# Ten node blocks and the index set-up ahead of the rounds, copies of x spread out, and no filler matmul ahead of the later turns

## Chip, core and metric
One Trainium2 chip, one core of it. The metric is the device time of one execution in microseconds (us). The engines are PE (TensorE, matmuls; PEld is its weight load), DVE (VectorE), ACT (ScalarE), POOL (GpSimd) and SP (SyncE); ACTq and SPq are the instruction queues of ACT and SP when they issue transfers.

## What is computed
A graph attention layer with residual and layer norm, over N = 100000 nodes of 128 features and E = 50000 edges sorted by their destination. Cut to what matters:

```python
h = (x @ W_node).reshape(N, 4, 32)
e = (edge_attr @ W_edge).reshape(-1, 4, 32)
score = s_src[src] + s_dst[dst] + sum(e * a_e)        # s_src = h . a_src, s_dst = h . a_dst
score = where(score >= 0, score, 0.2 * score)
alpha = segment_softmax(score, dst)
agg = segment_sum(alpha[..., None] * h[src], dst)     # deg = edges per node
out = agg / maximum(deg, 1)
return layernorm(x + out)
```

## The kernel before
The edges are cut into 391 tiles of 128 edges. 32 tiles make a group (13 groups, the last with 7), and two tiles make a pair, so a group has 16 pairs. The nodes are cut into 196 blocks of 512 rows, called quads in the code; `load_x` fetches two of them with one transfer into one of four buffers of `x_buf`.

Every engine runs an order that is written out by hand, and semaphores join them.

- **Set-up.** SP loads the first indices, weights and edge features, then all indices. DVE and PE turn the indices into columns in a chain of small steps (`early_ends`, `early_carry`, `early_columns`, `early_spans`, `early_hots`, `early_extras` on PE, with DVE work between them). At its end DVE signals `early_done`. POOL gathers the rows of x for the source and the destination of group 0 as soon as the first 128 index rows are turned (`src_ready`), and those of groups 1 and 2 only after `early_done`.
- **Rounds 0 to 3.** Round `i` has 16 slots. In slot `s` PE turns pair `s` of group `i` (`turn`, and `turn_own` for the destination rows in groups 0 to 2) and projects it (`project`). In the same slots it works off the quads: `q_turn(n)` transposes the four row blocks of quad n, ACT copies them out (`q_copy`), and `q_dot` multiplies them by a 96-wide weight, which gives the destination scores of every node. A table, `QUADS`, says which quads belong to which slot. From round 2 on, the slot also expands, scans and turns back the pair of group `i-2` (`expand`, DVE's scan, `back`), and its two tiles become ready for POOL (`z_full`).
- **Copies of x into y.** The result is collected in the DRAM tensor `y`. It starts as a copy of x, made by ten transfers of 5000 KB that ACT issues in its own order, one in each of slots 0 to 9 of round 0. POOL's first write to `y` waits for all ten (`y_done`).
- **Look-up stage.** After round 3, PE and DVE run 65 units of `spread`, `hot` and `look_up` for the destination scores, beside group 2's `expand` and `back`.
- **Later rounds**, `i` from 4 to 14. A slot holds `expand` of the next pair of group `i-2`, `look_up`, `spread`, `back`, `turn` of the next pair of group `i`, and `project`. `turn` begins here with `busy(bank)`: a matmul of the identity with itself, 384 columns wide, into the bank that the transposes behind it overwrite. Its result is never read. The same `busy` stands ahead of the 65 `spread`s of the look-up stage and stays there.
- **Writes and gathers on POOL.** For each block of 8 tiles POOL issues 8 indirect writes into `y` (from tile 96 on with addition), signals `landed` for the block before, and gathers the rows for the ring cells that this frees. The ring holds 192 cells. The last gathers are issued with 23 blocks of writes still to go.
- **Layer norm.** 25 chunks of 4096 rows (the last 1696) run through four buffers: SP loads a chunk from `y` once POOL has landed enough blocks and the chunk four before has been stored, DVE makes the statistics, ACT and DVE scale the rows, ACT issues the store. DVE and ACT come to chunk 0 only behind their last work of round 14.

The last chunk's load stands in SP's order behind the chunk that waits for POOL's very last block.

Of the kernel before, what the change touches and what calls it, by code (L numbers as in the profile page):

```python
# [17 lines left out]
def gnn_residual_layernorm(nc, x, src, dst, edge_attr, w_node, w_edge, attn, out):  # L18
# [29 lines left out]
    XB = 4  # L48
# [36 lines left out]

    ROUND_QUADS = (32, 48, 56, NS - 136)
    QUADS = []
    for a, n in zip((0, 32, 80, 136), ROUND_QUADS):
        for s in range(16):
            QUADS.append(list(range(a + n * s // 16, a + n * (s + 1) // 16)))  # L90
    SLOT_OF = {n: i for i, q in enumerate(QUADS) for n in q}
    assert len(SLOT_OF) == NS

    with ExitStack() as ctx:
# [341 lines left out]
        def _(sp):  # L436
# [46 lines left out]
            for c in range(XB, NS // 2):  # L483
                while nh < NH and SLOT_OF[2 * (c - XB) + 1] >= EH // 2 * (nh - 1):
                    load_edges(nh)
                    nh += 1
                load_x(c)
# [80 lines left out]
        def _(pe):  # L568
# [54 lines left out]

            early_steps = {1: early_ends, 2: early_carry, 3: early_columns, 5: early_spans, 7: early_hots, 9: early_extras}

            def q_turn(n):
# [32 lines left out]
            def busy(bank):  # L659
                pe.matmul(bank[:, 0:3 * P].rearrange("p (k e) -> p k e", k=3), ident[:],  # L660
                          ident[:].unsqueeze(1).to_broadcast([P, 3, P]), start=True, stop=True)
# [39 lines left out]
            def turn(g, m):  # L701
# [12 lines left out]
                elif k >= 1:  # L714
                    pe.wait_ge(xT_full, k)
                if k >= MIXED:
                    busy(bank)
                for u, t in enumerate(tiles):
# [90 lines left out]
            pe.wait_ge(pool_id, 1)  # L809
            early_0()  # L810
            for i in range(KG + 1):
                a, s_, b = i, i - 1, i - 2
                for s in range(16):
# [12 lines left out]
                    project(a, s)  # L826
                    if i == 0 and s in early_steps:
                        early_steps[s]()
                if b >= 0:
# [55 lines left out]
        def _(act):  # L885
# [81 lines left out]

            piece = N // 10
            for i in range(KG + 1):
                a, s_, b = i, i - 1, i - 2  # L970
                for s in range(16):
                    quads = QUADS[16 * i + s]
                    if s_ >= 0 and s == 8:
                        exps(s_)
                    if i == 0 and s < 10:
                        act.dma_start(y[s * piece:(s + 1) * piece, :].rearrange("(p r) f -> p r f", p=125),
                                      x[s * piece:(s + 1) * piece, :].rearrange("(p r) f -> p r f", p=125)
                                      ).then_inc(y_done, 16)
# [470 lines left out]
```

## Time and profile before

| | |
|---|---|
| median of 3 runs | 1596.35 us (1591.98 to 1598.17) |
| profiled execution, its own time | 1598.02 us |
| span of the profiled execution | 1596.2 us |
| PE busy | 985.6 us (62%) |
| POOL busy | 1030.2 us (65%) |
| DVE and ACT busy | 759.3 and 753.9 us (48% and 47%) |
| mean granted PE clock | 0.814 |

The span runs from the first to the last instruction; the rest of the execution's time lies around it. Busy shares are averages over stages with different limits, so each stage is read by itself. The granted clock is a share of 2.4 GHz; a value between 0.5 and 1 in a stretch means that PE was at 1.2 GHz for a part of it.

### The profile page before, as it was taken

Reading aid. Unit: us, or ns where it says so; the run is one execution under the profiler, and the core shown is the slowest. Engines: PE = TensorE matmul, PEld = TensorE weight load, DVE = VectorE, ACT = ScalarE, POOL = GpSimd, SP = SyncE. Lnnn points to the kernel's source line nnn. Section 1 sums busy time; section 2 is a strip of 40 time slices with the busy share of each in tenths; the row PEclk is TensorE's granted clock in tenths of the full one; section 3 lists DMA queues with packets and bytes.
Section 4 is the critical chain, followed back from the end, with each engine's and each line's share of the span. In section 5 each row is a group of like instructions: output and inputs, shape, how many; then the busy total and the mean of one; then the engine's idle time right before and its main releaser. Section 6 shows DMA issues by size and latency. Waiting matters only on the chain.

```text
span 1596.2 us, 23048 instructions
## 1 busy us (share of the span) xinstructions
PE 985.6 (62%) x7371; PEld 872.1 (55%) x7371; DVE 759.3 (48%) x2436; ACT 753.9 (47%) x2211; POOL 1030.2 (65%) x892
## 2 busy tenths in 40 slices
PE   0634389999999977788889889988774000000000
PEld 0533389999999756577777777777653000000000
DVE  3220000123333355446666656666667787777720
ACT  0211135555555300035555555556545987887721
POOL 4740577744777777755888888878888866775000
PEclk9866689999999999999999989999955555555555
DMA  9999986656667311113344334335455999999710
GB/s 266 322 342 350 338 235 201 193 176 190 189 206 212 100 53 52 52 52 52 57 55 70 55 54 72 52 65 102 37 122 106 309 372 374 375 366 352 300 56 35
DMA packets 149198, 278.20 MB, mean 174 GB/s; under 512 B 67220, under 2 KB 107704, under 8 KB 142032
## 3 DMA queue, kind: packets, MB, share of 16 engines
q1 hardware_dynamic: 83476, 116.75, 22.4%
q0 software_dynamic: 61136, 57.60, 20.9%
q10 hardware_dynamic: 4470, 102.40, 16.9%
q8 instruction: 62, 1.02, 0.3%
q14 instruction: 54, 0.44, 0.1%
HBM read 199.85 MB, written 128.02 MB: 205 GB/s over the span
## 4 chain that ended last, share of the span: by engine, by line
PE 51%; DMA 16%; DVE 14%; another core or an unknown queue 5%; issue 5%; ACT 5%; POOL 1%; SPq 0%; DVEq 0%; ACTq 0%
PE proj L645 11%; PE turned L660 6%; PE look L696 4%; PE mix L793 4%; PE proj L747 4%; DMA x_buf<-y 4%; DVE st L1393 4%; PE mix L796 3%; PE look L634 3%; PE mix L634 3%; DMA looked<-y 2%; DMA out_dram<-looked 2%; DMA ring<-in_x_dram,dst_col 2%; PE look L676 2%
## 5 line engine op out<-in xcount | busy, mean ns | idle before, releaser
L555 POOL DMA_INDIRECT y<-ring,put_col x295 | 463.8, 1572 | 148.2 <-issue 91.2
L527 POOL DMA_INDIRECT ring<-in_x_dram,src_col x391 | 378.3, 967 | 202.9 <-issue 118.5
L645 PE MATMUL proj<-w_wide,s_add 128*128 128x96 f32 x1568 | 210.9, 280 | 1.2 <-ACT looked L953 1.2
L645 PEld LDWEIGHTS proj<-w_wide,s_add 128*128 128x128 f32 x1568 | 199.4, 199 | 2.6 <-issue 2.2
L1322 DVE TENSOR_TENSOR_SCAN work<-decays,work,mix 128x256 f32<-128x256 f32 x195 | 143.9, 738 | 107.8 <-ACT decays L924 99.8
L894 ACT ACTIVATE work<-turned 128x384 f32<-128x384 f32 x195 | 95.8, 491 | 166.6 <-PE turned L720 163.3
L660 PE MATMUL turned<-ident 128*128 128x384 f32 x394 | 173.3, 523 | 0.0
L923 ACT ACTIVATE decays<-wm 128x2 f32<-128x2 f32 x196 | 40.3, 206 | 240.2 <-PE mix L796 239.0
L1198 DVE TENSOR_SCALAR work<-look,p_f 128x256 f32<-128x256 f32 x132 | 63.6, 482 | 147.7 <-PE look L676 145.3
L551 POOL DMA_INDIRECT y<-ring,put_col x96 | 93.9, 978 | 59.7 <-DVE ring L1332 34.1
L793 PE MATMUL mix<-ident,wm 128*128 128x128 f32 x391 | 87.4, 309 | 70.8 <-DVE ring L1310 33.4
L747 PE MATMUL proj<-w_all,work 128*128 128x132 f32 x782 | 125.6, 284 | 0.0
L932 ACT ACTIVATE ring<-mix,inv_deg 128x128 f32<-128x128 f32 x295 | 92.4, 364 | 67.0 <-PE mix L804 66.1
L909 ACT ACTIVATE ring<-proj 128x256 f32<-128x256 f32 x196 | 75.2, 384 | 95.8 <-PE proj L754 85.4
L1029 ACT ACTIVATE ring<-ring,nbias,rstd 128x128 f32<-128x128 f32 x300 | 117.8, 478 | 5.0 <-ACT looked L1029 2.5
L532 POOL DMA_INDIRECT ring<-in_x_dram,dst_col x96 | 92.0, 958 | 29.2 <-issue 28.9
L719 PE MATMUL turned<-ident,ring 128*128 128x128 f32 x391 | 78.6, 284 | 46.5 <-DMA ring<-in_x_dram,src_col 46.5
L747 PEld LDWEIGHTS proj<-w_all,work 128*128 128x128 f32 x782 | 106.6, 196 | 0.2
L719 PEld LDWEIGHTS turned<-ident,ring 128*128 128x128 f32 x391 | 55.0, 150 | 91.3 <-DMA ring<-in_x_dram,src_col 47.2
L696 PE MATMUL look<-looked,work 128*128 x656 | 93.4, 266 | 13.2 <-issue 10.0
L945 ACT ACTIVATE s_add<-look 128x512 f32<-128x512 f32 x98 | 58.6, 598 | 90.5 <-PE look L634 90.5
L696 PEld LDWEIGHTS look<-looked,work 128*128 128x128 f32 x656 | 87.7, 194 | 21.4 <-issue 21.3
(257 smaller groups left out, 2110.7 us busy)
## 6 DMA issues: line engine op xcount, KB each, us to landing
y<-in_x_dram ACTq DMA_DIRECT2D x10, 5000.0 KB, 35.2
x_buf<-in_x_dram SPq DMA_DIRECT2D x97, 512.0 KB
ring<-y SPq DMA_DIRECT2D x12, 2048.0 KB, 13.2
out_dram<-ring ACTq DMA_DIRECT2D x12, 2048.0 KB, 12.7
ef<-in_edge_attr_dram SPq DMA_DIRECT2D x24, 512.0 KB
x_buf<-y SPq DMA_DIRECT2D x6, 2048.0 KB
looked<-y SPq DMA_DIRECT2D x6, 2048.0 KB, 12.1
out_dram<-x_buf ACTq DMA_DIRECT2D x6, 2048.0 KB
```

What stands on the lines that cost most here:

```text
L527: nc.gpsimd.indirect_dma_start(ring[:, cell(t), :], None, x, bass.IndirectOffsetOnAxis(ap=src_col[:, t:t + 1], axis=0)).then_inc(got[cell( ...
L555: nc.gpsimd.indirect_dma_start(y, bass.IndirectOffsetOnAxis(ap=put_col[:, t:t + 1], axis=0), ring[:, cell(t), :], None, compute_op=ALU.add ...
L634: ins = pe.transpose(q_bank[n % 2][:, u * P:u * P + rows], x_buf[0:rows, c % XB, 4 * (n % 2) + u, :], ident[0:rows, 0:rows])
L645: ins = pe.matmul(q_psum[0:rows, a:a + WQ], q_work[n % 2][:, u * P:u * P + rows], w_wide[:], start=True, stop=True)
L660: pe.matmul(bank[:, 0:3 * P].rearrange("p (k e) -> p k e", k=3), ident[:], ident[:].unsqueeze(1).to_broadcast([P, 3, P]), start=True, stop ...
L696: ins = pe.matmul(look_at(o)[:, a:a + WIN * H], lo_hot[j % 2][:, u * P:(u + 1) * P], q_all[:, bass.ds(base, WIN), :].rearrange("p k h -> p ...
L719: pe.transpose(bank[:, u * P:(u + 1) * P], ring[:, cell(t), :], ident[:])
L747: pe.matmul(bank[:, u * HW:(u + 1) * HW], xT[b][:, u * P:(u + 1) * P], w_all[:], start=(u == 0), stop=False, skip_group_check=True)
L793: pe.transpose(bank[:, (2 + u) * P:(3 + u) * P], wm[g % 2][:, RR + 2 * m + u:RR + 2 * m + u + 1].to_broadcast([P, P]), ident[:])
L894: act.activation(xT[b], bank[:, 0:3 * P], ACT.Copy).then_inc(xT_full, 1)
L1029: act.activation(row, row, ACT.Identity, scale=rstd[b][0:n, r:r + 1], bias=nbias[b][0:n, r:r + 1]).then_inc(norm_act, 1)
L1322: dve.tensor_tensor_scan(zT[b][:, 0:n * P], decay[b][:, 0:n * P], mix_of(k)[:, 0:n * P], initial, ALU.mult, ALU.add).then_inc(scan_full, 1)
```

## The change
Four things are edited.

1. The first ten quads leave the slots and are worked off ahead of round 0, on PE interleaved with the six set-up steps, which leave the slots as well. On ACT the ten copies out of PSUM stand ahead of everything else.
2. The other 186 quads are spread 40, 52, 52 and 42 over rounds 0 to 3; before it was 32, 48, 56 and 60.
3. The ten copies of x into y are issued in every second slot: eight in round 0, two in slots 0 and 2 of round 1.
4. `turn` no longer calls `busy` in the later rounds (132 calls of two PE records each). The 65 calls in `spread` stay.

```diff
+    FIRST = 10
-    ROUND_QUADS = (32, 48, 56, NS - 136)
+    ROUND_QUADS = (40, 52, 52, NS - 154)
     QUADS = []
-    for a, n in zip((0, 32, 80, 136), ROUND_QUADS):
+    for a, n in zip((10, 50, 102, 154), ROUND_QUADS):
...
-                while nh < NH and SLOT_OF[2 * (c - XB) + 1] >= EH // 2 * (nh - 1):
+                while nh < NH and SLOT_OF.get(2 * (c - XB) + 1, 0) >= EH // 2 * (nh - 1):
...
-            early_steps = {1: early_ends, 2: early_carry, 3: early_columns, 5: early_spans, 7: early_hots, 9: early_extras}
...
-                if k >= MIXED:
-                    busy(bank)
...
             early_0()
+            q_quads([0, 1])
+            early_ends()
+            q_quads([2])
+            early_carry()
+            q_quads([3])
+            early_columns()
+            q_quads([4, 5])
+            early_spans()
+            q_quads([6, 7])
+            early_hots()
+            q_quads([8, 9])
+            early_extras()
...
-                    if i == 0 and s in early_steps:
-                        early_steps[s]()
...
             piece = N // 10
+            q_quads(range(FIRST))
...
-                    if i == 0 and s < 10:
-                        act.dma_start(y[s * piece:(s + 1) * piece, :].rearrange("(p r) f -> p r f", p=125),
-                                      x[s * piece:(s + 1) * piece, :].rearrange("(p r) f -> p r f", p=125)
+                    v = 8 * i + s // 2
+                    if s % 2 == 0 and v < 10:
+                        act.dma_start(y[v * piece:(v + 1) * piece, :].rearrange("(p r) f -> p r f", p=125),
+                                      x[v * piece:(v + 1) * piece, :].rearrange("(p r) f -> p r f", p=125)
```

PE's order before, at the end of slot 0 and through slot 1 of round 0 (`look` and `mix1` are the two banks into which quads are turned; the row that writes `stage` is `early_ends`):

```order
L754 MATMUL proj0<-w_edg,work 128x2x4
L719 MATMUL turned0<-ident,ring 128x128 x2
L720 MATMUL turned0<-ident,ef 128x128
L729 MATMUL turned1<-ident,ring 128x128 x2
L634 MATMUL look<-ident,x_buf 128x128 x4
L645 MATMUL proj1<-w_wide,s_add 128x96 x4
L634 MATMUL mix1<-ident,x_buf 128x128 x4
L645 MATMUL proj1<-w_wide,s_add 128x96 x4
L747 MATMUL proj0<-w_all,work 128x132 x2
L752 MATMUL proj0<-w_dst,work 128x4 x2
L754 MATMUL proj0<-w_edg,work 128x2x4
L577 MATMUL stage<-ident,ring 1x128 x4
```

And now, from PE's first instruction of the index set-up on:

```order
L572 MATMUL mix0<-ident,ring 128x128
L573 MATMUL mix0<-ident,ring 128x128
L633 MATMUL look<-ident,x_buf 128x128 x4
L633 MATMUL mix1<-ident,x_buf 128x128 x4
L644 MATMUL proj1<-w_wide,s_add 128x96 x4
L578 MATMUL stage<-ident,ring 1x128 x4
L633 MATMUL look<-ident,x_buf 128x128 x4
L644 MATMUL proj1<-w_wide,s_add 128x96 x4
L584 MATMUL mix0<-ident,ring 128x1 x4
```

`early_ends` (now line 578) has two quads ahead of it and no turned pair. No instruction of PE before the tenth quad now needs a gathered row.

ACT's order before, from its start:

```order
L976 DMA y<-in_x_dram 80x16000
L894 ACT_TABLE_LOAD
L894 ACTIVATE work<-turned0 128x384
L902 ACTIVATE work<-turned1 128x256
L945 ACTIVATE s_add<-look 128x512
```

And now, at the last two of the ten quads and behind them:

```order
L952 ACTIVATE s_add<-look 128x512
L952 ACTIVATE s_add<-mix1 128x512
L985 DMA y<-in_x_dram 80x16000
L901 ACTIVATE work<-turned0 128x384
L909 ACTIVATE work<-turned1 128x256
```

The first copy of x was ACT's first instruction and waited for nothing; it now stands behind the copies of ten quads.

PE's order in one slot of a later round, before and then now (`work` ahead of `L660` is the scanned pair, `L660` is `busy`):

```order
L793 MATMUL mix1<-ident,wm0 128x128 x2
L796 MATMUL mix1<-ident,ring 128x128 x2
L694 ISA
L696 MATMUL look<-looked,work 128x32
L694 ISA
L696 MATMUL look<-looked,work 128x32
L676 MATMUL look<-ident,lo_col 128x128 x2
L804 MATMUL mix0<-ident,work 128x128 x2
L660 MATMUL turned1<-ident 128x384
L719 MATMUL turned1<-ident,ring 128x128 x2
L720 MATMUL turned1<-ident,ef 128x128
L747 MATMUL proj0<-w_all,work 128x132 x2
```

```order
L790 MATMUL mix1<-ident,wm0 128x128 x2
L793 MATMUL mix1<-ident,ring 128x128 x2
L693 ISA
L695 MATMUL look<-looked,work 128x32
L693 ISA
L695 MATMUL look<-looked,work 128x32
L675 MATMUL look<-ident,lo_col 128x128 x2
L801 MATMUL mix0<-ident,work 128x128 x2
L716 MATMUL turned1<-ident,ring 128x128 x2
L717 MATMUL turned1<-ident,ef 128x128
L744 MATMUL proj0<-w_all,work 128x132 x2
```

Only the matmul is gone; the order of the others stands.

## Rows read from the trace of the kernel before

**Rows 1.** The page: the span, and PE's granted clock in 40 slices.

```profile
span 1596.2 us, 23048 instructions
PEclk9866689999999999999999989999955555555555
```

**Rows 2.** Busy time by stretch: PE, PEld, DVE, ACT, POOL, clock, DMA share, GB/s.

```profile
61.00:212.00 151.00, 55.77 (x368) 52.02 (x368) 17.91 (x45) 19.44 (x49) 64.70 (x69) 0.65 1.00 340
...
434.00:545.00 111.00, 109.42 (x992) 107.86 (x991) 36.34 (x93) 59.49 (x151) 84.29 (x88) 1.00 0.65 193
...
780.00:1124.00 344.00, 307.84 (x2264) 262.91 (x2262) 218.27 (x516) 196.52 (x680) 278.78 (x215) 0.97 0.41 66
...
1222.00:1496.00 274.00, 0.48 (x1) 0.18 (x1) 215.05 (x1052) 221.22 (x574) 182.13 (x117) 0.50 1.01 339
```

**Rows 3.** Order of time at the start, ACT's, SP's and DVE's: start, us, instruction [idle before].

```profile
0.75 0.62 ACTq L976 DMA_DIRECT2D y<-in_x_dram  x1
...
4.65 16.27 SPq L445 DMA_DIRECT2D x_buf<-in_x_dram  x1
...
19.59 0.23 DVE L1075 CAST ring<-ring 128x128 f32<-128x128 int32 x1 [17.47 <-DMA ring<-in_dst_dram]
```

**Rows 4.** Order of time, DVE and POOL: the index chain and POOL's wait for it.

```profile
26.34 0.43 DVE L1093 CAST ring<-ring 128x384 f32<-128x384 int32 x1 [2.28 <-DMA ring<-in_dst_dram]
...
108.16 0.57 DVE L1143 CAST ring<-stage 128x391 int32<-128x391 f32 x1 [41.19 <-PE mix L604]
...
155.87 0.74 DVE L1174 COPY ring<-mix 128x97 f32<-128x97 f32 x4 [36.75 <-PE mix L611]
...
169.26 0.95 POOL L527 DMA_INDIRECT ring<-in_x_dram,src_col  x1 [65.89 <-DVEq L1191]
```

**Rows 5.** PE's waits from 61 to 231 us, and ACT's second and tenth copy of x.

```profile
PE look L634 <- DMA x_buf<-in_x_dram: 57.2, 4, 31.2
...
44.82 0.50 ACTq L976 DMA_DIRECT2D y<-in_x_dram  x1
...
160.01 0.50 ACTq L976 DMA_DIRECT2D y<-in_x_dram  x1
```

**Rows 6.** Order of time on ACT: two slots with two quads each, two neighbouring quads.

```profile
226.40 0.38 ACT L909 ACTIVATE ring<-proj 128x256 f32<-128x256 f32 x1 [1.32 <-PE proj L754]
...
230.65 0.39 ACT L909 ACTIVATE ring<-proj 128x256 f32<-128x256 f32 x1 [1.31 <-PE proj L754]
...
271.69 0.60 ACT L945 ACTIVATE s_add<-mix 128x512 f32<-128x512 f32 x1
272.99 0.60 ACT L945 ACTIVATE s_add<-look 128x512 f32<-128x512 f32 x1 [0.70 <-PE look L634]
```

**Rows 7.** Order of time on POOL: first write, last gather ahead of tile 96, its write.

```profile
330.14 1.00 POOL L551 DMA_INDIRECT y<-ring,put_col  x1 [0.30 <-issue]
...
704.81 0.95 POOL L527 DMA_INDIRECT ring<-in_x_dram,src_col  x1 [0.30 <-issue]
732.42 1.64 POOL L555 DMA_INDIRECT y<-ring,put_col  x1 [26.66 <-ACT ring L932]
```

**Rows 8.** Groups by line, 780 to 1124 us: count | busy, mean ns | idle before.

```profile
L660 PE MATMUL turned<-ident 128*128 128x384 f32 x190 | 80.1, 504 | 0.0
...
L793 PE MATMUL mix<-ident,wm 128*128 128x128 f32 x190 | 39.3, 289 | 23.9 <-DVE ring L1310 23.9
```

**Rows 9.** Busy time by stretch, PE alone, at a round's end: PE busy, clock, DMA.

```profile
1005.00:1009.00 4.00, 2.13 (x17) 1.00 0.44 40
1009.00:1013.00 4.00, 3.79 (x16) 0.61 0.36 32
```

**Rows 10.** Order of time on DVE and SP: the layer norm's first statistics, last loads.

```profile
1222.36 6.26 DVE L1393 BATCH_NORM_STATS2 st<-x_buf 128x6 f32<-128x128 f32 x32
...
1471.82 17.17 SPq L506 DMA_DIRECT2D ring<-y  x2
1496.33 0.27 SPq L506 DMA_DIRECT2D x_buf<-y  x1
```

More of the change, by code:

```diff
@@ L91, in gnn_residual_layernorm @@
     SLOT_OF = {n: i for i, q in enumerate(QUADS) for n in q}
-    assert len(SLOT_OF) == NS
+    assert len(SLOT_OF) == NS - FIRST
     with ExitStack() as ctx:
```

## The prediction
> **What bounds the kernel now.** I read the page first, for its span and its slices, then the busy time by stretch, then the order of time at the borders between stages. Five stages come out.
>
> To about 231 us PE is short of data. From 61 to 212 us it is busy for 55.8 of 151 us while the DMA share is 1.00 at 340 GB/s, and its clock is 0.65 [rows 2]; its longest waits are for `x_buf`, 57.2 us in four pieces [rows 5]. What fills the DMA engines is the copy of x: nine of the ten transfers are issued between 44.8 and 160.0 us [rows 5]. From 231 to 545 us (rounds 1 to 3) PE is the limit: 109.4 of 111 us busy in round 3, at full clock [rows 2]. Then comes the look-up stage, which the edit leaves alone. From 732 us on POOL is the limit: it waited 26.66 us for the first tile of group 3 [rows 7] and from there on issues without a stop, 278.8 us busy in 344 us with 215 instructions [rows 2], which with 0.30 us of issue behind each [rows 7] makes 343.3. PE runs beside it, ahead of it in tiles, but not idle: 307.8 of 344 us [rows 2]. What PE's rounds still decide is when the layer norm starts, at 1222.4 us [rows 10]. The layer norm is bound by the DMA engines (share 1.01 at 339 GB/s, [rows 2]), and near its end it meets POOL once more: SP needs 17.17 us for two loads at 1471.8 us, because the second waits for POOL's last block, and the last chunk is issued at 1496.3 [rows 10]. The 99.9 us behind that are one small load, its rows and its store, and nothing in the edit touches them.
>
> So two paths lead to 1496.3: POOL's, which has about 8 us of slack (its last block lands at about 1488, 17 us after 1471.8), and that of PE's rounds and the layer norm.
>
> **The change, part by part.**
>
> *Start.* The first copy of x is ACT's first instruction; the index loads issued beside it arrive at 19.6 us, and SP stands 16.3 us at its first `x_buf` load [rows 3]. With the copy gone from there, I take both as some 12 us earlier (bounds 0 and 17.5, the whole of DVE's wait). The index chain runs from 26.3 to 169.3 us [rows 4], 143 us, of which its two longest waits for a PE that stands in a slot behind starved loads are 41.2 and 36.8. Without any slot between its steps it takes at most 143 - 78 = 65 us, so it ends by 26 + 65 = 91 us even with no earlier start. POOL's first 64 gathers take 64 x 1.25 = 80 us [rows 4, 7] and end at about 91 us. So POOL's 65.89 us of idle time [rows 4] goes entirely. But its gathers for rounds 1 and 2 were ahead of PE by round 1 already, so this by itself buys nothing at 732 us; it only makes room.
>
> *Copies and quads.* This is the term that decides the front. Before, nine copies took from 44.8 to about 212 us, 18.6 us each, and in that time the loads for 18 quads landed: two quads for each copy in flight. The copies do not shrink. Now the first is issued behind quad 9, at about 50 us; the 19 us at the very start, in which a copy ran free of charge, are lost. Behind it a slot in round 0 holds 2.5 quads, so 5 quads pass between two copies, and `x_buf` holds 8 quads in advance. The first three copies go out in a row (50, 60, 70 us) and end at 50 + 3 x 18.6 = 106; the fourth needs 15 quads and has 8 + 6. From there each copy has a cycle of 18.6 us plus about 3 us for the missing 3 quads, say 22 us: the eighth is issued at 108 + 4 x 22 = 196 us, round 0 ends at about 220, and the last two copies hold round 1's first slots until about 262. By then 10 + 40 + 10 = 60 quads and 19 slots are done. A slot without its quads costs 4.25 - 2 x 1.30 = 1.65 us and a quad 1.30 [rows 6]. Before, round 0 ended at 230.7 [rows 6] with 32 quads, and a slot of round 1 takes 1.65 + 3 x 1.30 = 5.55 us: at 262 us that is 21.6 slots and 48.9 quads. From there PE is the limit in both, so round 3 ends earlier by 11.1 x 1.30 - 2.6 x 1.65 = 14.4 - 4.3 = 10, with the earlier start of the chain **11 us**. By the same count round 2 starts at 262 + 13 x 1.65 + 42 x 1.30 = 338 us, 16 us later than before (230.7 + 16 x 5.55 = 320, and 322 by the order of time), since quads were pulled ahead of it. POOL needs 704.8 + 1 - 330.1 = 376 us from its first write to readiness for tile 96 [rows 7]; its first write comes at 338 + 7 = 345, readiness at 721. PE's side delivers tile 96 at 732.4 - 11 = 721. Both agree at -11 us; POOL's slack of 26.66 us there is used up. Bounds: no gain at all if starved loads cost one more copy (+8), and -27, the slack, if the copies leave the loads more room.
>
> *No `busy` in 132 turns.* In 344 us of later rounds there are 95 of them, 0.504 x 2 = 1.0 us each by the mean [rows 8], of which I estimate 0.65 us as time that the next matmul can't use, since the ends of records overlap, and a slot takes 344 / 95 = 3.62 us [rows 8], of which PE is busy for 307.8 / 95 = 3.24 [rows 2]. If PE alone set the slot, 128 slots would save 83 us. It doesn't: in a slot with DVE's message PE waits for it (23.9 us in all, [rows 8]), and there the busy matmul stood in time that is now waiting. Taking the saving as a half or less, 0.25 to 0.35 us per slot, the rounds from 687 to 1137 us would take 420 instead of 451 us **if the clock stays**: -31. Against it stands the clock. At each round's end PE has a light stretch, and the clock falls behind it: 2.13 of 4 us busy, then 0.61 [rows 9]. Without the busy matmul many more stretches are that light. PE's own work in a slot without it, 3.24 - 1.0 = 2.2 us at full clock, becomes 4.4 at the lower level, and with a few of DVE's waits a slot takes some 4.65 us, against 420 / 128 = 3.28 at full clock; but it is then dense, which is what lifted the clock again right behind [rows 9]. I take PE at the lower level for a quarter of this stage (bounds: the 3 per cent of now, a mean clock of 0.97 in [rows 2], and all of it). With a share f the 128 slots take 128 / ((1 - f)/3.28 + f/4.65): 420 us for 0, 453 for 0.25, 492 for 0.5, 595 for 1. So this edit comes out at +2, rounded to **0 us**.
>
> The Trainium skill, "TensorE: Matmul & The Clock Gate", section "HAM oscillation — how this bites in real kernels", warns that a kernel whose PE work comes in bursts with pauses between them falls back to the half clock in each pause and starts each burst cold. By that rule alone the stage would be at f near 0.5 to 1, which is the second rival below; the rows show one fall per round, with the filler in place.
>
> *End.* Both paths come earlier by 11 us at 732 us, POOL's keeps that, PE's too, so the layer norm starts at 1211 and the last load is issued at 1485 us. Sum: 1598.0 - 11 + 0 = 1587 us against the profiled execution's own time, which lies 1.7 us above the median of the runs shown; I forecast **1586 us**.
>
> **Rivals.**
>
> *The clock holds (-31 in the rounds).* For it: 90% of PE's time is busy there, and only one fall per round. Then the layer norm starts at 1180, but POOL's last block still lands at 1488 - 11 = 1477, so the last load is issued at 1478, 18 us early: 1578 us. That is also why a faster PE can't bring more.
>
> *The clock falls and stays low for half of the rounds or more.* Against POOL nothing changes, but the layer norm starts later: at f = 0.5 by 41 - 11 = 30 us, and nearly all of that reaches the end, since its 274 us are DMA time [rows 2] that only lose some of POOL's writes: 1625 us. It decides from about f = 0.3 (+15). At f = 1 it is 1700 us or more. For it: light stretches behind every wait for the message [rows 8], and from 1160 us on, with no turns left, the clock stays at 0.5 for good [rows 1]. Against it: dense PE work at the low clock.
>
> *The spread copies starve the quads after all.* One more copy's worth of waiting, 19 us, turns -11 into +8: 1605 us.
>
> *The front gives more,* up to POOL's old slack, -27: 1570 us.
>
> **How the numbers follow.** Chances: the forecast (clock low for 15 to 35 per cent, front -5 to -17) 0.42, 1574 to 1600; clock holds 0.15; clock low for half or more 0.22; starved quads 0.12; more at the front 0.09. The range of 8 in 10 is 1568 to 1632. A measurement of this kernel tells about 0.5% from no change, 8 us. Faster: 0.23 of the forecast's 0.42, the 0.15 and the 0.09, so 0.47. Same: 0.16 and a few hundredths of the others, 0.23. Slower: 0.30.
>
> **What would show it.** First indices well before 19.6 us; POOL without a break before its 129th gather; the first copy at about 50 us, the last at about 243; PE still waiting for `x_buf` in slots of round 0; round 3's end near 534 us; POOL's write of tile 96 at 721 with next to no wait. In 780 to 1124 us a mean clock near 0.87 and slots still near 3.6 us. The layer norm's first statistics near 1211 and the last load near 1485. I am wrong if the clock is below 0.8 in the later rounds, or if PE waits for loads past 280 us.

## The result, and the profile after

The change made the kernel slower by a little: 1601.18 us (median of 20 runs, 1588.45 to 1607.49) against 1592.47 us (20 runs, 1584.37 to 1601.77) for the kernel before on the same chip, a ratio of 1.0046 with a 95% interval of 1.0028 to 1.0064. The forecast was 1586 us and faster; the time lies in its range of 1568 to 1632, the direction was the other one. The profiled execution took 1601.8 us, with a span of 1600.0 and a mean granted clock of 0.779; it lies 0.6 us above its median, while the profile of before lies 5.5 us above the median of these 20 runs. So the two profiles show some 5 us less of a difference than the medians do. Ratios, here and below, are taken over the fast executions of a kernel, so they are not exactly the quotients of the medians beside them.

The page of the changed kernel, PE's granted clock in 40 slices, and the three costliest waits ahead of groups that the text below speaks of (line, engine, operation, count | busy, mean ns | idle before, and what ended it):

```profile
span 1600.0 us, 22520 instructions
...
PEclk8877776999999999878898898899865555555555
...
L552 POOL DMA_INDIRECT y<-ring,put_col x96 | 93.8, 977 | 173.2 <-DVE ring L1341 148.2
...
L790 PE MATMUL mix<-ident,wm 128*128 128x128 f32 x391 | 90.4, 317 | 90.1 <-DVE ring L1319 52.1
...
L633 PE MATMUL look<-ident,x_buf 128*128 128x128 f32 x392 | 63.5, 288 | 120.2 <-DMA x_buf<-in_x_dram 120.2
```

Two things stand out beside [rows 1]: the clock is below 9 in all but a few slices of the later rounds, and PE waits 120.2 us for `x_buf`. The 96 writes of groups 0 to 2 on POOL (`L552`) now stand behind 148.2 us of idle time.

Busy time by stretch in the changed kernel, in the columns of [rows 2]:

```profile
60.00:212.00 152.00, 76.37 (x616) 75.54 (x614) 0.00 (x0) 36.05 (x91) 115.13 (x122) 0.74 1.00 338
231.00:330.00 99.00, 72.02 (x619) 71.37 (x617) 8.37 (x30) 35.53 (x88) 14.53 (x16) 0.84 0.70 222
434.00:545.00 111.00, 111.00 (x1016) 110.52 (x1015) 43.83 (x112) 62.62 (x167) 84.48 (x88) 1.00 0.63 184
780.00:1124.00 344.00, 276.64 (x2064) 259.92 (x2064) 217.77 (x515) 177.84 (x677) 278.38 (x216) 0.88 0.41 66
1231.00:1502.00 271.00, 0.47 (x1) 0.18 (x1) 214.59 (x1052) 223.23 (x579) 182.14 (x117) 0.50 1.03 347
```

PE does more before 212 us than before (76.4 us of work, not 55.8), but in 231 to 330 us, where nothing held it before, it now works for only 72.0 of 99 us. Beyond 780 us POOL's 278.4 us are what they were: its stage has the same pace.

The start and the front in the changed kernel, each in order of time: DVE's first index work, the end of the index chain, POOL at its 65th gather, PE's wait in rounds 0 and 1 as a sum (us, times, longest), and the two longest of those waits by themselves:

```profile
3.60 0.23 DVE L1084 CAST ring<-ring 128x128 f32<-128x128 int32 x1 [1.48 <-DMA ring<-in_dst_dram]
...
53.66 0.23 DVE L1196 COPY head_hot<-ring 128x128 f32<-128x128 f32 x1
...
89.69 0.95 POOL L528 DMA_INDIRECT ring<-in_x_dram,src_col  x1 [0.30 <-issue]
```

```profile
PE look L633 <- DMA x_buf<-in_x_dram: 114.6, 5, 26.7
```

```profile
224.21 1.11 PE L633 MATMUL look<-ident,x_buf 128*128 128x128 f32 x4 [22.10 <-DMA x_buf<-in_x_dram]
...
271.95 1.12 PE L633 MATMUL look<-ident,x_buf 128*128 128x128 f32 x4 [26.74 <-DMA x_buf<-in_x_dram]
```

The indices come 16.0 us earlier than in [rows 3], the index chain ends at 53.9 us, and the 65th gather has no wait ahead of it and comes at 89.7 instead of 169.3 us [rows 4]. (The prediction calls it the 129th; group 0 has 32 tiles with two gathers each, so 64 stand ahead of it.) But the 57.2 us of [rows 5] have become 114.6, and the last of these waits ends at 272 us, long past round 0. A part of that is an exchange. From 40 to 360 us PE of the kernel before also waited 30.3 and 8.7 us for gathered rows, and those waits are gone: 96.2 us of waits for data became 114.6.

POOL's first write, its last gather ahead of tile 96, and that write, in the changed kernel; then DVE's first statistics of the layer norm and SP's last two rows:

```profile
366.25 1.11 POOL L552 DMA_INDIRECT y<-ring,put_col  x1 [116.16 <-DVE ring L1341]
...
739.62 0.95 POOL L528 DMA_INDIRECT ring<-in_x_dram,src_col  x1 [0.30 <-issue]
742.43 1.64 POOL L556 DMA_INDIRECT y<-ring,put_col  x1 [1.86 <-ACT ring L939]
```

```profile
1231.31 0.84 DVE L1402 BATCH_NORM_STATS2 st<-x_buf 128x6 f32<-128x128 f32 x4
...
1476.16 18.38 SPq L507 DMA_DIRECT2D ring<-y  x2
1502.45 0.27 SPq L507 DMA_DIRECT2D x_buf<-y  x1
```

Against [rows 7] the first write is 36 us late, tile 96 is 10 us late, and of the wait in front of it 1.86 us are left: POOL used to have 26.66 us in hand there and now comes hardly earlier than the tile. From there the delay passes through: 8.9 us at the layer norm's start and 6.1 at the last load [rows 10].

Where did the time go? DMA queues in two stretches in which copies of x are in flight. q10 is ACT's queue (the copies), q1 is SP's (the loads of x), q0 is POOL's (the gathers); the columns are records, MB, and share of the 16 engines. First the kernel before, 61 to 96 us, then the changed one, 60 to 81 us:

```profile
q10 hardware_dynamic: 224, 11.33, 91.6%
q0 software_dynamic: 224, 0.46, 6.2%
q1 hardware_dynamic: 224, 0.45, 4.0%
```

```profile
q10 hardware_dynamic: 119, 6.59, 88.2%
q0 software_dynamic: 121, 0.27, 6.4%
q1 hardware_dynamic: 121, 0.25, 5.2%
```

The counts are the point: 224, 224 and 224; 119, 121 and 121. While all three queues have work, the DMA engines serve them in turn, one record of each. A record of the copy is one contiguous piece, 64000 bytes here; one of a load or a gather is some 2 KB (0.25 MB / 121). So while a copy flies, loads get 0.25 MB in 21 us, 12 GB/s, and a quad of 0.26 MB lands once in 22 us. This holds before the change and after it. The Trainium skill, "DMA: Bandwidth & Descriptors", section "Queues, rings and completion order", says that each engine goes round the queues that have work, a whole packet at a time. The equal counts agree with the turns. The same section gives 9 to 17 descriptors as typical for such a packet. Here a turn held one record: from 72 to 76 us, with 16 engines, the changed kernel's three queues have 21 records each. If a record of the trace is a descriptor, these turns were shorter than the typical ones, and the measurement decides.

### The profile page after: what moved, and what is told of

Read it like the earlier page. It is cut to its first block, busy times and chain, and to the rows that moved or that the text cites. A ratio compares the mean times of both kernels' runs of the same rounds, so it can differ in the third digit from the quotient of the medians.

```text
span 1600.0 us, 22520 instructions
## 1 busy us (share of the span) xinstructions
PE 947.6 (59%) x7107; PEld 875.9 (55%) x7107; DVE 758.3 (47%) x2436; ACT 731.3 (46%) x2211; POOL 1031.7 (64%) x892
## 4 chain that ended last, share of the span: by engine, by line
PE 45%; DMA 24%; DVE 18%; issue 5%; ACT 4%; SPq 1%; DVEq 0%; ACTq 0%
DMA x_buf<-in_x_dram 11%; PE proj L644 9%; PE look L695 5%; PE mix L790 4%; DMA x_buf<-y 4%; DVE st L1402 4%; PE proj L744 3%; PE mix L793 3%; PE turned L659 3%; DVE ring L1319 3%; DMA out_dram<-x_buf 2%; DVE work L1207 2%; PE look L633 2%; PE look L675 2%; PE mix L633 2%
## 5 line engine op out<-in xcount | busy, mean ns | idle before, releaser
L552 POOL DMA_INDIRECT y<-ring,put_col x96 | 93.8, 977 | 173.2 <-DVE ring L1341 148.2
L744 PE MATMUL proj<-w_all,work 128*128 128x132 f32 x782 | 136.2, 301 | 0.5 <-ACT s_add L1005 0.5
L633 PE MATMUL look<-ident,x_buf 128*128 128x128 f32 x392 | 63.5, 288 | 120.2 <-DMA x_buf<-in_x_dram 120.2
L916 ACT ACTIVATE ring<-proj 128x256 f32<-128x256 f32 x196 | 75.0, 383 | 97.1 <-PE proj L751 96.2
L744 PEld LDWEIGHTS proj<-w_all,work 128*128 128x128 f32 x782 | 116.5, 212 | 0.8 <-issue 0.7
L633 PEld LDWEIGHTS look<-ident,x_buf 128*128 128x128 f32 x392 | 48.9, 152 | 121.5 <-DMA x_buf<-in_x_dram 121.4
L695 PE MATMUL look<-looked,work 128*128 x656 | 106.2, 289 | 14.4 <-issue 8.5
L695 PEld LDWEIGHTS look<-looked,work 128*128 128x128 f32 x656 | 102.1, 222 | 22.7 <-issue 22.5
L790 PEld LDWEIGHTS mix<-ident,wm 128*128 128x128 f32 x391 | 47.6, 158 | 108.0 <-DVE ring L1319 60.8
## 6 DMA issues: line engine op xcount, KB each, us to landing
ring<-y SPq DMA_DIRECT2D x12, 2048.0 KB, 12.6
```

The lines of the kernel that those rows point to most:

```text
L552: nc.gpsimd.indirect_dma_start(y, bass.IndirectOffsetOnAxis(ap=put_col[:, t:t + 1], axis=0), ring[:, cell(t), :], None).then_inc(put_done[ ...
L633: ins = pe.transpose(q_bank[n % 2][:, u * P:u * P + rows], x_buf[0:rows, c % XB, 4 * (n % 2) + u, :], ident[0:rows, 0:rows])
L695: ins = pe.matmul(look_at(o)[:, a:a + WIN * H], lo_hot[j % 2][:, u * P:(u + 1) * P], q_all[:, bass.ds(base, WIN), :].rearrange("p k h -> p ...
L744: pe.matmul(bank[:, u * HW:(u + 1) * HW], xT[b][:, u * P:(u + 1) * P], w_all[:], start=(u == 0), stop=False, skip_group_check=True)
L790: pe.transpose(bank[:, (2 + u) * P:(3 + u) * P], wm[g % 2][:, RR + 2 * m + u:RR + 2 * m + u + 1].to_broadcast([P, P]), ident[:])
```

## The experiments

Ratios are to the kernel before in runs on the same chip, with 95% intervals where the text gives them. Its median on these chips was 1596.21 us for e1 to e4, 1598.44 for e5 to e8 and 1592.29 for e9 to e11, so compare medians only within such a set, and ratios across sets only as far as their intervals allow. e4, e9, e10 and e11 have four executions each. The milestones come from each profile's order of time: round 2's start is PE's 65th turned tile, the last quad is PE's last matmul with `w_wide`, and POOL is ready when it starts its last gather ahead of the tile.

| | median us | ratio | round 2 starts | POOL's last gather ahead of tile 96 | tile 96 written | last quad | layer norm starts |
|---|---|---|---|---|---|---|---|
| before | 1592.47 | 1 | 322.0 | 704.8 | 732.4 | 540.6 | 1222.4 |
| changed | 1601.18 | 1.0046 | 358.5 | 739.6 | 742.4 | 547.5 | 1231.3 |
| e1 front only | 1606.19 | 1.0060 | 359.2 | 739.8 | 741.1 | 548.1 | 1222.1 |
| e2 no filler only | 1597.24 | 0.9981 | 324.0 | 708.7 | 738.1 | 542.5 | 1219.2 |
| e3 quads as before | 1597.86 | 1.0007 | 330.1 | 712.7 | 734.5 | 548.6 | 1223.4 |
| e4 pieces of 2560 B | 1559.21 | 0.9738 | 315.3 | 696.3 | 702.9 | 504.2 | 1190.5 |
| e5 first copy first | 1603.53 | 1.0036 | 361.8 | 742.8 | 745.7 | 550.8 | 1224.2 |
| e6 before, 12800 B | 1589.14 | 0.9940 | 322.0 | 706.8 | 730.9 | 540.6 | 1221.6 |
| e7 changed, 12800 B | 1585.80 | 0.9916 | 342.5 | 723.6 | 728.8 | 531.5 | 1213.3 |
| e8 combination | 1596.88 | 0.9984 | 325.0 | 708.9 | 737.6 | 543.5 | 1226.5 |
| e9 before, 2560 B | 1568.32 | 0.9878 | 301.0 | 690.1 | 703.3 | 519.6 | 1193.3 |
| e10 e4 with filler | 1555.74 | 0.9788 | 312.9 | 694.7 | 695.9 | 501.9 | 1178.1 |
| e11 25 copies | 1545.52 | 0.9733 | 299.4 | 680.5 | 688.2 | 488.4 | 1169.3 |

**e1: the front alone**, the changed kernel with the matmul back.

```diff
+                if k >= MIXED:
+                    busy(bank)
```

> The three edits of the beginning alone, with the filler matmul kept in the later turns. Theory: the loss of the changed kernel comes from the front (POOL's first write at 366 instead of 330 us, since round 2 starts 36 us later), so this kernel is as slow as the changed one: about 1.005 of the kernel before, first write at 366, write of tile 96 at 742, layer norm at about 1227. Rival: the front is worth about -10 us and the missing filler costs more than that; then this kernel is at 0.993.

1606.19 us, 1.006 [1.0023, 1.0098]: the front makes the loss by itself. Up to tile 96 its milestones are the changed kernel's to within 1.3 us. At tile 96 POOL waits for nothing in e1, so here POOL alone sets the 741.1 us. Its profiled execution took 1594.31 us, 12 us less than its median, so what the table shows of its end is early, and the trace doesn't show where behind tile 96 the median's 10 us arise.

**e2: no filler matmul, and nothing else**, the kernel before with those two lines taken out.

> The kernel before without the filler matmul in the later turns, beginning as before. Theory: mean clock 0.88 between 780 and 1124 us, but slots of unchanged length; layer norm's first statistics within 5 us of 1222 us, write of tile 96 at 732, ratio 1.000 to 1.003. Rival (the filler is what matters): layer norm at 1235 or later and a ratio of 1.008.

1597.24 us, 0.9981 [0.9937, 1.0025]. Later rounds of e1 and then of e2, in the columns of [rows 2]:

```profile
780.00:1124.00 344.00, 307.54 (x2263) 262.62 (x2262) 218.46 (x516) 196.13 (x680) 278.77 (x215) 0.97 0.42 65
```

```profile
780.00:1124.00 344.00, 274.52 (x2109) 257.96 (x2109) 224.17 (x530) 181.67 (x689) 278.75 (x215) 0.90 0.42 66
```

The filler keeps the clock at 0.97 instead of 0.90, and POOL issues 278.8 us of work in both. PE is busy 33 us less, even at the lower clock, and that doesn't reach the end. One expectation missed: tile 96 was written at 738.1 us, not 732. Behind the look-up stage, from 700 to 745 us, the clock is 0.70 in e2 and 0.73 in the changed kernel, but 1.00 in the kernel before and in e1. So without the filler PE's side comes some 4 to 6 us later at tile 96; the time of e2 shows nothing of it.

**e3: the quads spread as before behind the first ten.**

```diff
-    ROUND_QUADS = (40, 52, 52, NS - 154)
+    ROUND_QUADS = (30, 40, 56, NS - 136)
...
-    for a, n in zip((10, 50, 102, 154), ROUND_QUADS):
+    for a, n in zip((10, 40, 80, 136), ROUND_QUADS):
```

> The changed kernel with its 186 quads spread 30, 40, 56 and 60 over the rounds instead of 40, 52, 52, 42, so that as many quads stand ahead of round 2 as in the kernel before (80). Theory (POOL starts late because 22 more quads stand ahead of round 2): round 2 starts 22 x 1.3 = 28 us or a little less earlier, POOL's first write at about 340, tile 96 at about 735 and no longer bound by POOL; 5 to 8 us faster than the changed kernel, ratio about 1.000. Rival (the starved loads set round 2's start whatever the spread): first write at 360 or later, ratio still 1.005.

1597.86 us, 1.0007 [0.9971, 1.0043]. Tile 96 in e3, on POOL:

```profile
734.51 1.64 POOL L556 DMA_INDIRECT y<-ring,put_col  x1 [20.87 <-ACT ring L939]
```

Round 2 comes 28 us earlier than in the changed kernel, POOL has 20.87 us in hand again and waits for the tile. But PE's last quad is where it was (548.6 and 547.5 us): the table decides when POOL may start, not when PE is done. So the loss has two halves. The quads moved ahead of round 2 take POOL's slack, and the starved loads make PE late. With the second alone, in e3, the interval holds 1; with both, in e1 on the same chip, the ratio is 1.006 (8.3 us between the medians; e1 also has the filler, which made no difference in e2). The new table on the kernel before wasn't run.

The 742.4 us of the changed kernel hold a third part. Its last quad is 1 us earlier than e3's, yet its tile is 8 us later: from 650 to 700 us, in the look-up stage, its clock was 0.86, and 0.99 in e3. What brought this fall about stays open, and e1 (0.97 there) reached 741.1 without it, because POOL came no earlier.

**e4: copies in small pieces**, the changed kernel with the same bytes in pieces of 2560 bytes.

```diff
-                        act.dma_start(y[v * piece:(v + 1) * piece, :].rearrange("(p r) f -> p r f", p=125),
-                                      x[v * piece:(v + 1) * piece, :].rearrange("(p r) f -> p r f", p=125)
+                        act.dma_start(y[v * piece:(v + 1) * piece, :].rearrange("(k p r) f -> p k (r f)", p=80, k=25),
+                                      x[v * piece:(v + 1) * piece, :].rearrange("(k p r) f -> p k (r f)", p=80, k=25)
```

> The changed kernel with each copy of x into y cut into pieces of 2560 bytes (25 x 80 per copy) instead of 64000 bytes; same bytes, same issue places. Theory: the x_buf loads starve because each of the DMA engines takes a 64000-byte piece of the copy between two small pieces of a load (12 GB/s for loads and gathers each while a copy is in flight). With small pieces they share, PE's waits for x_buf fall from 115 us to under 40, round 2 starts 50 us or more earlier, tile 96 is written 30 to 90 us earlier and the kernel takes 0.95 to 0.98 of before. Rival: the DMA engines are simply full, whatever the pieces; then the waits stay above 90 us and the ratio at 1.00, or above it if small pieces make the copy slower.

1559.21 us, 0.9738 [0.9659, 0.9817]. The same 21 us as above, 60 to 81 us, by queue:

```profile
q10 hardware_dynamic: 1651, 4.19, 51.6%
q1 hardware_dynamic: 1498, 2.90, 36.3%
q0 software_dynamic: 554, 1.12, 14.7%
```

Loads get 2.90 MB instead of 0.25. PE's waits in 40 to 300 us (us in total, times, longest):

```profile
PE proj L644 <- ACT s_add L952: 55.5, 6, 15.2
...
PE look L633 <- DMA x_buf<-in_x_dram: 2.9, 1, 2.9
```

Round 2 starts 43 us earlier than in the changed kernel (50 or more were expected) and tile 96 comes 39.5 us earlier. The wait for loads is gone, from 114.6 to 2.9 us. A new one took half of its place: ACT's queue now stands up to 16.09 us at the issue of one copy of 2000 pieces, and PE waits for the quads that ACT copies behind it.

**e5: the first copy back at ACT's start.**

```diff
+            copy_x(0)
             q_quads(range(FIRST))
...
-                    v = 8 * i + s // 2
+                    v = 1 + 8 * i + s // 2
```

> The changed kernel with the first copy of x issued at the very start again, and the other nine in the even slots from slot 0 on; pieces of 64000 bytes as they were. Theory: the copy at the start holds up the first index loads (POOL's first gather at about 21.6 us instead of 5.7), which costs nothing, since POOL's gathers are not late; the last copy ends some 25 us earlier, and round 2 starts 10 to 20 us earlier than the changed kernel's 358: first write at 345 to 355, tile 96 at 733, ratio about 1.000. Rival: one copy fewer behind quad 9 changes nothing; first write at 362 or later, ratio 1.005.

1603.53 us, 1.0036 [1.0005, 1.0068], and round 2 at 361.8 us, not 10 to 20 us earlier but 3 later: a miss. PE's longest wait before 70 us in e5, and the copy's share of 5 to 20 us:

```profile
PE mix L572 <- DVEq L1090: 20.0, 1, 20.0
```

```profile
q10 hardware_dynamic: 80, 4.10, 81.3%
q1 hardware_dynamic: 742, 0.42, 11.4%
```

In the same 15 us of the changed kernel SP's queue moves 3.72 MB. The copy at the start isn't free once quads and indices are needed there: PE's first wait for the turned indices grows from 4.2 to 20.0 us, by 15.8 us, which is about what the copy takes.

**e6: the kernel before with pieces of 12800 bytes** (`k=5` in the form of e4).

> The kernel before with each copy of x cut into 400 pieces of 12800 bytes instead of 80 of 64000. Theory: PE's waits for x_buf and for gathered rows (57 and 46 us) shrink to half or less, because each DMA engine comes back to the loads five times as often; round 2 starts at 290 instead of 322 us, ratio 0.98. Rival: unchanged, ratio 1.00.

1589.14 us, 0.994 [0.9905, 0.9975]. The time went the right way, by a third of what was expected, but the mechanism missed. Round 2 starts at 322.0 us as before, not at 290. The waits for gathered rows shrink to 3.6 us, and those for `x_buf` grow from 57.2 to 104.6 us, the longest to 54.2. SP stands for 63.84 us, to 196.7, at the issue of the load of x that PE waits for longest; the part on the prediction comes back to it.

**e7: the changed kernel with pieces of 12800 bytes.**

> The changed kernel with pieces of 12800 bytes. With pieces of 2560 bytes PE no longer waited for loads, but ACT stood up to 16 us at the issue of a copy (2000 pieces each) and PE behind it. Theory: 400 pieces per copy don't block ACT (issue under 1 us each), and the loads get between the 12 GB/s of the 64000-byte pieces and what they got with 2560; PE waits for x_buf 30 to 70 us; round 2 starts at 300 to 330, ratio 0.965 to 0.985. Rival: ACT stands as long, ratio 0.974 or above.

1585.8 us, 0.9916 [0.988, 0.9952], short of the expected range; round 2 starts at 342.5 us, not by 330. 60 to 81 us by queue:

```profile
q10 hardware_dynamic: 461, 5.70, 70.9%
q0 software_dynamic: 459, 0.93, 15.1%
q1 hardware_dynamic: 460, 0.91, 13.0%
```

One turn each again, at a fifth of the piece: loads get 0.91 MB, 43 GB/s, a quad in 6 us. PE still waits 84.1 us for them, more than the 30 to 70 expected; SP stands for 43.38 and 26.57 us at two of its issues. With 2560 bytes a piece is about as long as a load's record, and in e4 the copy's queue and the loads' had 51.6 and 36.3% of the engines' time.

**e8: the combination**, pieces of 12800 bytes, the first copy at the start, and the quads as in e3.

> Pieces of 12800 bytes, the first copy at the very start, the quads spread 30, 40, 56, 60. Theory: the early transfer time is used again and round 2 starts with 22 quads fewer ahead of it; round 2 at about 290 us, first write at 297, tile 96 at 690, ratio 0.955 to 0.97. Rival (PE's total work to round 3's end is what matters, not where the quads stand): no faster than the kernel with small pieces alone.

1596.88 us, 0.9984 [0.9949, 1.002]: a clear miss. POOL is ready at 708.9 us, but PE's last quad is at 543.5 instead of e7's 531.5, and POOL waits 27.77 us for tile 96. e3 showed, with large pieces, that the table doesn't move the last quad, so the first copy at the start is the suspect. But in e5 it cost only 3 us there, and the two edits weren't tried apart at this piece size: where the 12 us come from stays open. In e8 SP stands for 61.68 us at one issue, the longest of the kernels with the new front.

**e9: the kernel before with pieces of 2560 bytes** (the edit of e4, none of the change).

> The kernel before, with the ten copies of x moved in pieces of 2560 bytes instead of 64000, all issued in slots 0 to 9 as before. Theory A (the size of the pieces alone frees the loads, whatever the order of the front): loads for quads arrive at 44 to 142 GB/s beside a copy, round 0 ends 20 us or more earlier than at 230.5 us, and the whole takes some 15 to 40 us less than the kernel before, ratio 0.975 to 0.99. Theory B (small pieces pay only together with copies spread over every second slot, since ACT stands at each issue while the queue is full): ten issues in ten neighbouring slots block ACT by 16 us each and PE with it, round 0 ends no earlier, ratio 0.995 to 1.02.

1568.32 us, 0.9878 [0.9823, 0.9933]. This is theory A's range, though ACT does stand up to 20.4 us at an issue, as B has it, and PE waits 72.3 us for the quads that ACT copies; round 0 still ends at 209.5 instead of 230.5 us. So the size of the pieces alone gives the kernel before 24 us, without any of the change.

**e10: e4 with the filler matmul put back.**

> The changed kernel with pieces of 2560 bytes and with the extra matmul ahead of the later turns put back. Once the front is no longer starved of loads, does the extra matmul matter? Theory A (POOL sets the later rounds, PE has room): tile 96 is written at about 703 us as with pieces of 2560 bytes alone, the clock in the rounds is 0.97 instead of 0.88, and the time is within 0.5% of that kernel's 1559 us, ratio to the kernel before 0.97 to 0.98. Theory B (PE is now the later one, since the front moved POOL's work ahead): the extra matmul costs 0.3 us a slot, and the layer norm starts 10 to 30 us later than at 1190.5 us, ratio 0.98 to 0.99.

1555.74 us, 0.9788 [0.9726, 0.9851]. Tile 96 comes at 695.9 us, 7 us earlier than in e4, so the extra matmul isn't paid for even here; its layer norm starts 12 us earlier than e4's, which ran on another chip, and whether the filler helps a few us in this form stays open. The comparison that counts is with e9, from the same chip: they differ by the change's front alone, 1567.49 to 1570.44 us against 1548.66 to 1559.45, **12.6 us in favour of the new front**.

**e11: 25 copies of 800 pieces**, one in each slot.

```diff
-            piece = N // 10
+            piece = N // 25
...
-                    v = 8 * i + s // 2
-                    if s % 2 == 0 and v < 10:
+                    v = 16 * i + s
+                    if v < 25:
```

> The changed kernel with pieces of 2560 bytes and x copied by 25 transfers of 800 pieces (one in each slot up to slot 8 of round 1) instead of 10 of 2000. Theory A (ACT stands at the issue of a transfer of 2000 pieces, 16.1 us at the longest, and PE behind it for 55.5 us in all; shorter transfers fit the queue): ACT's longest issue falls below 8 us, PE's waits for ACT's copies of quads fall to under 30 us, tile 96 is written 10 to 20 us earlier than 702.9 us, ratio 0.96 to 0.97. Theory B (the front is then bound by the DMA engines' bytes, not by who waits where): ACT's blocking only turns into waits for loads, tile 96 stays at 695 to 705 us, ratio 0.97 to 0.98.

1545.52 us, 0.9733 [0.9679, 0.9788], the fastest of its chip: 1542.44 to 1547.11 us against 1548.66 to 1559.45 for e10, which also has the filler. Against e4, on another chip, the ratios (0.9733 and 0.9738) tell nothing apart. Theory A held in all but the ratio, which had to be 0.97 or less. PE's waits in 40 to 300 us in e11:

```profile
PE look L633 <- DMA x_buf<-in_x_dram: 24.1, 3, 11.0
PE proj L644 <- ACT s_add L952: 22.5, 7, 7.1
```

ACT's longest issue is 7.95 us, and 58.4 us of waits in e4 have become 46.6. The copies end at 260 us (264 in the changed kernel, 258 in e4), with PE 14 quads further on at 212 us than in the changed kernel (61 and 47).

## Why the prediction was wrong

**The step that failed: "two quads for each copy in flight", and from 262 us "PE is the limit in both".** The first divided the 18 quads that landed between 44.8 and 212 us by nine copies. But a copy takes 16 us, not 18.6 (11.33 MB in 35 us above make 15.8 for 5.12 MB); the nine ended near 201 us, and from 141 to 153 us none was in flight. A copy lets through 12 GB/s x 16 us = 0.19 MB, 0.75 quad. The rest landed between copies. SP's queue in the changed kernel from 125 to 141 us, 16 us with no copy in flight but for its ends:

```profile
q1 hardware_dynamic: 1051, 2.02, 40.3%
```

That is 2.02 MB, ten times as much in the same time. The ten copies take about 160 us wherever they stand. Spreading them puts gaps between them, here four of some 50 us together, and takes nothing off the 160.

The forecast for their end was nearly right: done at 264 us (262), with 57 quads (60). That was luck, since too many quads for each copy made up for the gaps that it left out. But PE stood from 245 to 272 us for the next one, and started again at a low clock. Busy time by stretch in the changed kernel from there on:

```profile
264.00:272.00 8.00, 0.05 (x1) 0.05 (x1) 0.00 (x0) 0.00 (x0) 0.00 (x0) 0.50 0.87 277
272.00:300.00 28.00, 28.00 (x219) 27.91 (x219) 2.18 (x8) 12.15 (x29) 0.00 (x0) 0.85 0.40 122
300.00:358.00 58.00, 57.53 (x524) 56.89 (x522) 5.36 (x17) 29.41 (x72) 0.00 (x0) 1.00 0.51 154
```

With 57 quads and 18.2 slots at 264 us, where the kernel before had 49 and 21.7, PE was 8 x 1.30 - 3.5 x 1.65 = 4.6 us ahead. It then waited 8 us more, and a clock of 0.85 over 28 us is 8.4 us at half speed, 4.2 lost: 4.6 - 8 - 4.2 = -7.6, and the last quad did come 6.9 us late. The forecast had +10 in that place, so some 5 us were fewer quads, 8 the wait that outlasts the copy, and 4 the clock, which the prediction had not counted in the front at all. The larger part, 12 of 17 us, is thus what came after the copies.

**What turns don't explain: the longest wait.** SP's issues ahead of it, and its queue from 236 to 264 us, while two copies were in flight:

```profile
228.27 0.47 SPq L462 DMA_DIRECT2D ef<-in_edge_attr_dram  x1
233.00 32.73 SPq L446 DMA_DIRECT2D x_buf<-in_x_dram  x1
```

```profile
q10 hardware_dynamic: 161, 9.15, 93.9%
q0 software_dynamic: 165, 0.34, 5.2%
q1 hardware_dynamic: 29, 0.01, 0.1%
```

The counts of the copy and the gathers are equal here too, but the loads' queue moved next to nothing. SP stood for 32.73 us at the issue of one load of x, right behind a load of edge features, until the copies were done, and this load holds the quad that PE waited for until 272 us: 29 loads of two quads were issued ahead of it, and PE had turned 58 quads. The same stand follows an edge-feature load in the kernel before (47.81 us; its longest wait was for a load issued earlier), in e6 (63.84, and there PE's longest wait is for the load that stood) and in e7 (43.38). With pieces of 2560 bytes it is at most 12.53 us, in e10. An edge-feature load is 512 KB in some 2000 records of under 512 bytes, where a load of x has some 256 records. That it is these records that hold the queue is argued, not shown: no run has the edge-feature load in larger records or outside the copies.

**What hung on it.** Round 2 started at 358.5 us instead of 338 and POOL wrote first at 366.3 instead of 345. POOL then needed 373.4 + 1 us to tile 96, as forecast (376), so it was ready at 741 instead of 721. PE's last quad came 7 us later instead of 11 earlier, and the clock in the look-up stage took some more. The term of -11 us measured about +10 at tile 96 and +8.7 in the medians. This is the rival "the spread copies starve the quads after all", one more copy's worth of waiting, +8 and 1605 us, given 0.12. It deserved far more: the profile of before had the count of records in it, 224 for 224, and only the share of 1.00 was read.

**Right: the start.** Indices 16.0 us earlier (forecast 12, at most 17.5), the 65th gather at 89.7 us (forecast 91), POOL's 65.89 us gone, and nothing bought by it at tile 96. The index chain was done at 53.9 us, far within its bound of 91. Left out were PE's waits for gathered rows, 39.0 us before and none after; in their place PE waited longer for `x_buf`.

**Right in form: the two sides meet at tile 96.** The slack of 26.66 us was used up to the last 1.86. But both arrived at 742, not at 721. That they meet so closely is in part luck, since PE's side has the clock's fall in the look-up stage in it; e3 shows what the quad table made of POOL's half.

**Right for the whole time: no `busy`, 0 us.** The clock in 780 to 1124 us was 0.88 (forecast 0.87) with 95 slots in 344 us as before, and e2 puts the edit at 0.9981 [0.9937, 1.0025]. What it costs at tile 96, 738.1 us for 732.4 in e2, the forecast didn't have. The rival in which the clock stays low for half of the rounds didn't come, nor did the one in which it holds. With two levels a mean of 0.88 is 0.24 of the time at the lower one. The Trainium skill, "TensorE: Matmul & The Clock Gate", section "HAM oscillation — how this bites in real kernels", warns of a cold start behind each pause. The trace agrees that there are such falls (0.97 with the filler, 0.88 without), but three quarters of the time was at the full clock, and POOL, not PE, set the stage's pace.

**Right: the end** (271 us from the layer norm's start to the last load, before 274), shifted by what the front did to it.

**Was the -11 itself sound?** With the loads no longer starved, the same front gives 12.6 us (e9 against e10). That number doesn't confirm the working. With small pieces PE waits for the quads that ACT copies, 72.3 us in e9 and 55.9 in e10, and the prediction's sum has no such wait. It shows that the front helps once the loads get their share; how much of it comes by the terms of the sum stays open.

## What to carry to other kernels

When a bulk copy flies beside small loads, don't ask how busy the DMA engines are but how many bytes each queue gets in that stretch, and compare the counts of records: with turns of one record each, the queue with the larger pieces takes the bandwidth. Look as well at how long each issue stands. Cut the bulk transfer into pieces of the size of the loads' own before moving it about, and into transfers short enough that the engine that issues them doesn't stand. And look at what a wait that "ends early" feeds: work pulled ahead of a round whose output starts the bounding engine takes that engine's slack.

## What the runs showed of the hardware

- Three queues with work took turns record by record: 119/121/121 with pieces of 64000 bytes, 461/459/460 with 12800. With 2560 bytes the counts were not equal: 1651 for the copy, 1498 for the loads, 554 for the gathers. Loads beside a copy got 12, 43 and 138 GB/s (0.25, 0.91 and 2.90 MB in 21 us) with pieces of 64000, 12800 and 2560 bytes.
- Small pieces didn't make the copy dear: in those 21 us all queues together moved 7.11 MB with the large pieces and 8.25 MB with the small ones, 339 and 393 GB/s.
- A copy of 2000 pieces could hold the issuing engine for up to 16.09 us in e4 and 20.44 in e9, one of 800 for up to 7.95 us; one of 80 large pieces took 0.50 to 0.62 us. SP stood for 32.73 us (changed kernel), 47.81 (before) and 63.84 (e6) at a load issued behind an edge-feature load while copies were in flight.
- PE resumed at a mean granted clock of 0.85 over 28 us behind a wait of 26.7 us, though it was busy for all of them.
- Without the filler matmul the granted clock was 0.70 to 0.74 from 700 to 745 us (e2, changed, e3), with it 1.00 (before, e1); in 780 to 1124 us it was 0.87 to 0.90 without (e2, e3, e4, e11, changed) and 0.96 or 0.97 with it (before, e1, e9, e10).
